# An LSTM recurrence on one core: the output gate multiplied last, into banks of its own, with a tangent of its own

## The chip, the core and the metric

The kernel runs on one core of one Trainium2 chip. The metric is the device time of one launch in microseconds (us). The engines are named as the profile names them: PE multiplies matrices, with PEld for the loading of its weights; DVE is the vector engine; ACT evaluates functions such as tanh; POOL is the general engine; SP starts the transfers. They run side by side and wait for one another by semaphores. PE writes its results into PSUM, eight banks of 512 fp32 columns; the other data lie in SBUF.

## The reference

The reference is a decoder of twelve blocks, each followed by a layer norm, over 16 sequences of 128 tokens and 128 channels, in fp32. Only the first block matters here. It runs an LSTM with 20 hidden units over the 128 tokens of each sequence, turns its outputs into positions and widths of a Gaussian window, and averages the input with these windows. The LSTM's step is a strict recurrence, in which `h` of one token is needed for the gates of the next:

```
xg = x @ W_ih.T + b_ih + b_hh
def step((h, c), xg_t):
    g = xg_t + h @ W_hh.T
    i, f, gg, o = split(g, 4)
    c = sigmoid(f) * c + sigmoid(i) * tanh(gg)
    h = sigmoid(o) * tanh(c)
```

## The kernel before

The program is one stream of instructions for each engine, in a fixed order that is written by hand; the engines meet only at semaphores. Nothing plans or reorders the work. The recurrence comes first, as 128 steps written out without a loop, and all 16 sequences go through a step together: the 20 hidden units lie on 20 partitions, the 16 sequences are columns. The eleven other blocks follow on all engines when the recurrence and the windows are done.

A sigmoid is computed as a tangent, sigmoid(z) = (tanh(z/2) + 1) / 2. The halves are folded into the weights of the three sigmoid gates ahead of the recurrence, so that one tanh instruction serves all four gates. The weights of `W_ih` and `W_hh` lie in the order i, f, o, g, 20 columns each.

A step goes round like this:

1. PE (L1438) waits for the hidden state `hid` and multiplies it with the four blocks of `W_hh`, adding to what the bank already holds. In fp32 the trace shows two matmul records for each gate, so eight in a step. The last one gives one increment to `gates_sum`.
2. ACT (L1461) waits for it and takes the tanh of all four gates at once, 20 partitions by 64 columns, from PSUM into `gates`.
3. DVE (L1476) forms (i+1)*g and (f+1)*c in one instruction on 32 columns, and (L1478) adds them to the new cell.
4. ACT (L1464) takes the tanh of the cell. DVE (L1481) multiplies it with (o+1) into `hid`, which releases PE.

Two banks (`gate_banks`) hold the gates of eight steps each. While one of them is in use, PE fills the other in the steps with k below 4 or from 8 to 11, one gate in each such step: the products of the inputs (L1420, two records) and the biases (L1423). They are issued behind the step's own matmuls. In each step PE also issues a small product (`musig`, L1428) from the hidden state of the step before.

Other work lies in the gaps. ACT sums absolute weights in the steps 16 to 23 (`abs_act`, L1265), directly behind the tanh of the cell. POOL prepares masks and rounds weights in pieces that wait for `hid_new`, one piece for each step (L1360 to L1395). SP's transfers run from the start of the kernel.

Of the kernel before, what the change touches and what calls it, by code (L numbers as in the profile page):

```python
# [25 lines left out]
ACT = mybir.ActivationFunctionType  # L26
ALU = mybir.AluOpType
AXX = mybir.AxisListType.X

BATCH, TOK, DIM, HEADS = 16, 128, 128, 16  # L30
# [4 lines left out]
LSTM_H, REG = 20, 5  # L35
# [19 lines left out]
class Columns:  # L55
# [9 lines left out]
    def __call__(self, name, of=0, width=None):  # L65
# [12 lines left out]
BIAS = Columns(("ih", 80), ("hh", 80), ("x0", 512), ("reg_out", 128), ("lin", 512), ("x1", 384),  # L78
               ("ff1_up", FF), ("ff1_down", 128), ("mlp_v", 128),
               ("self2_out", 128), ("x2", 512), ("mqa", 512), ("mqa_turned", 256), ("experts", EXPERTS * FF))  # L80
# [40 lines left out]
def decoder(nc, x_tok, x_T, ctx_tok, ctx_T, mask, mask_row, w_early, w_late, w_rest, bias, cols, rows,  # L121
            const, out, last=S_MOE):
    ctx = ExitStack()
    with ctx:
        def sb(name, shape, dt=F32):
            return ctx.enter_context(nc.sbuf_tensor(name, shape, dt))

        def sem(name):
# [9 lines left out]
        bias3 = sb("bias3", [128, 128 * BIAS_COLS], BF16)  # L138
        minus_round = sb("minus_round", [128, 1])
        plus_round = sb("plus_round", [128, 1])  # L140
        half_b = sb("half_b", [128, 128], BF16)
# [5 lines left out]
        ones_b = sb("ones_b", [128, 128], BF16)  # L147
# [5 lines left out]
        gates = sb("gates", [LSTM_H, 5, BATCH])  # L153
        prod = sb("prod", [LSTM_H, 2, BATCH])
        tanh_c = sb("tanh_c", [LSTM_H, BATCH])
        hid = [sb(f"hid{k}", [128, BATCH]) for k in range(2)]
# [9 lines left out]
        ps = [[ctx.enter_context(nc.psum_tensor(f"ps{s}_{k}", [128, 512], F32)) for k in range(4)]  # L166
              for s in range(2)]
# [3 lines left out]
        def cst(name):  # L171
            return C[:, CONST(name)]
# [23 lines left out]
        gates_sum = sem("gates_sum")  # L196
        gates_tanh = sem("gates_tanh")
        cell_new = sem("cell_new")
        cell_tanh = sem("cell_tanh")
# [1055 lines left out]
        def W_of(name, of=0, width=None):  # L1255
            return (WA if name in W_EARLY.at or name in W_LATE.at else WB)[:, name_cols(name, of, width)]
# [145 lines left out]

        STEPS, HALF = 16, 8
        gate_banks = [ps[0][1], ps[0][2]]
        ms_bank = ps[1][0]
        ms_all = arena[1][0:BATCH, 8832:9344].rearrange("p (t n) -> p t n", n=4)
        scan_t = arena[1][0:BATCH, 9344:10112].rearrange("p (n t) -> p n t", n=6)

        def lstm_pe(pe):
            pe.wait_ge(bias_rows, 48)  # L1410
            pe.wait_ge(const_b, 1)

            def bank(half):
                return gate_banks[half][0:LSTM_H, :].rearrange("p (t g b) -> p t g b", t=HALF, g=4)

            def inputs(it, half, gt):

                xs = xT_all[:, :, bass.ds(it * STEPS + half * HALF, HALF)].rearrange("p b t -> p t b")
                o = bank(half % 2)[:, :, gt, :]
                nc.tensor.matmul(o, W_of("ih")[:, 20 * gt:20 * gt + 20], xs, start=gt == 0, stop=False,  # L1420
                                 skip_group_check=True)
                for name in ("ih", "hh"):
                    nc.tensor.matmul(o, bias3[:, BIAS(name, 20 * gt, 20)],  # L1423
                                     (half_b if gt < 3 else ones_b)[:, :].rearrange("p (t b) -> p t b", t=HALF),
                                     start=False, stop=False, skip_group_check=True)

            def musig(g, h):
                return nc.tensor.matmul(ms_bank[0:BATCH, 4 * g:4 * g + 4], h, W_of("musig"), start=True, stop=True,  # L1428
                                        skip_group_check=True)

            for gt in range(4):
                inputs(0, 0, gt)
            for g in range(TOK):
                it, k = g // STEPS, g % STEPS
                h = hid[(k + 1) % 2][:, :]
                pe.wait_ge(hid_new, g + 1)
                for gt in range(4):
                    mm = nc.tensor.matmul(bank(k // HALF)[:, k % HALF, gt, :], W_of("hh")[:, 20 * gt:20 * gt + 20], h,  # L1438
                                          start=False, stop=True, skip_group_check=True)
                mm.then_inc(gates_sum, 1)  # L1440
                if g > 0:
                    musig(g - 1, h)
                if k < 4:
                    inputs(it, 1, k)
                elif HALF <= k < HALF + 4 and it + 1 < TOK // STEPS:
                    inputs(it, 2, k - HALF)
                if g == MEAN_AT:
                    mean_pe(pe)
            pe.wait_ge(hid_new, TOK + 1)
            musig(TOK - 1, hid[1][:, :]).then_inc(musig_sum, 1)  # L1450

            pe.wait_ge(scan_out, 2)
            nc.tensor.transpose(ps[0][1][:, 0:16], scan_t[:, 4, :], ident[0:16, 0:16])
            nc.tensor.transpose(ps[0][1][:, 16:32], scan_t[:, 5, :], ident[0:16, 0:16]).then_inc(scan_ps, 1)

        def lstm_act(act):
            for g in range(TOK):
                k = g % STEPS
                sums = gate_banks[k // HALF][0:LSTM_H, :].rearrange("p (t n) -> p t n", t=HALF)
                act.wait_ge(gates_sum, g + 1)  # L1460
                nc.scalar.activation(gates[:, 0:4, :].rearrange("p g b -> p (g b)"), sums[:, k % HALF, :],  # L1461
                                     ACT.Tanh).then_inc(gates_tanh, 1)
                act.wait_ge(cell_new, g + 1)
                nc.scalar.activation(tanh_c[:, :], gates[:, 4, :], ACT.Tanh, scale=0.5).then_inc(cell_tanh, 1)  # L1464
                if ABS_FROM <= g < ABS_FROM + 2 * len(TERN):
                    abs_act(act, g - ABS_FROM)
            act.wait_ge(scan_out, 1)
            nc.scalar.activation(scan_t[:, 3, :], scan_t[:, 3, :], ACT.Exp, scale=-1.0).then_inc(scan_exp, 1)

        def lstm_dve(dve):  # L1470
            dve.sem_inc(hid_new, 1)

            for g in range(TOK):
                dve.wait_ge(gates_tanh, g + 1)

                nc.vector.scalar_tensor_tensor(prod[:, :, :], gates[:, 0:2, :], 1.0, gates[:, 3:5, :], ALU.add, ALU.mult)  # L1476
                dve.drain()
                nc.vector.scalar_tensor_tensor(gates[:, 4, :], prod[:, 1, :], 0.5, prod[:, 0, :],  # L1478
                                               ALU.mult, ALU.add).then_inc(cell_new, 1)
                dve.wait_ge(cell_tanh, g + 1)  # L1480
                nc.vector.scalar_tensor_tensor(hid[g % 2][0:LSTM_H, :], gates[:, 2, :], 1.0, tanh_c[:, :],  # L1481
                                               ALU.add, ALU.mult).then_inc(hid_new, 1)
                if MEAN_FROM <= g < MEAN_FROM + 5:
                    mean_dve(dve, g - MEAN_FROM)
            dve.wait_ge(musig_sum, 1)
            z = ms_all[:, :, :]
            nc.vector.tensor_tensor(z, ms_bank[0:BATCH, :].rearrange("p (t n) -> p t n", n=4),
                                    R[0:BATCH, ROWS("mu_b")].unsqueeze(1).broadcast_to([BATCH, TOK, 4]), ALU.add)
            dve.drain()
            zc = z.rearrange("p t n -> p n t")  # L1490
            nc.vector.tensor_copy(scan_t[:, 3, :], zc[:, 3, :]).then_inc(scan_out, 1)
            nc.vector.tensor_scalar(scan_t[:, 0:3, :], zc[:, 0:3, :], 0.0, None, ALU.max)
            dve.drain()

            nc.vector.tensor_tensor(scan_t[:, 2, :], scan_t[:, 2, :], cst("step")[0:BATCH, :], ALU.mult)
            dve.drain()
            nc.vector.scalar_tensor_tensor(scan_t[:, 1, :], scan_t[:, 1, :], 1.0 / TOK, scan_t[:, 2, :], ALU.mult, ALU.add)
            dve.drain()
            nc.vector.tensor_tensor_scan(scan_t[:, 4, :], scan_t[:, 0, :], scan_t[:, 1, :], 0.0, ALU.mult, ALU.add)
            dve.drain()  # L1500
            nc.vector.tensor_scalar(scan_t[:, 4, :], scan_t[:, 4, :], -1.0, None, ALU.mult)
            dve.wait_ge(scan_exp, 1)

            nc.vector.tensor_scalar(scan_t[:, 5, :], scan_t[:, 3, :], 1.0, None, ALU.add)
            dve.drain()
            dve.sem_inc(scan_out, 1)
            dve.wait_ge(scan_ps, 1)
            nc.vector.tensor_copy(mu_cols[:, 0:2, :], ps[0][1][:, 0:32].rearrange("p (a b) -> p a b", a=2))
            dve.drain()
            nc.vector.scalar_tensor_tensor(mu_cols[:, 1, :], mu_cols[:, 1, :], -0.5, mu_cols[:, 1, :], ALU.mult, ALU.mult)  # L1510
            dve.drain()
            dve.sem_inc(scan_cols, 1)
# [1514 lines left out]
```

## Time and profile before

| what | value |
|---|---|
| median of 3 runs | 2310.85 us |
| lowest and highest | 2310.67 and 2315.17 us |
| span of the profiled execution, from first to last instruction | 2305.7 us |
| time of the profiled execution beside its span | not given; only the span is |
| TensorE's granted clock, mean over the span | 0.891 |

The span is one execution; the median of the runs lies 5.15 us above it. In the views an instruction is named by its engine, the line of the kernel and the tile that it writes; "idle before" is the time for which its engine had nothing to do ahead of it, and the arrow names the instruction whose end released it.

### The profile page before, as it was taken

What the parts mean: (1) busy time and instruction counts of PE and PEld (TensorE: products, weight loads), DVE (VectorE), ACT (ScalarE), POOL (GpSimd) and SP (SyncE); (2) the same over time, 40 slices, a digit from 0 to 9 for tenths busy, and PEclk for the clock granted to TensorE, in tenths of its full rate; (3) what the DMA queues carried; (4) which work ended last, traced back from release to release, by engine and by line L of the source; (5) the groups of instructions that cost most, each with busy time, mean ns of one, the idle gap of its engine ahead of it and who ended that gap; (6) DMA issues with size and microseconds to landing.
All of it is one profiled execution on the core that took longest, in us unless ns stands there. A gap on an engine that the chain in (4) does not pass through costs nothing.

```text
span 2305.7 us, 45150 instructions
## 1 busy us (share of the span) xinstructions
PE 1649.5 (72%) x14699; PEld 1055.1 (46%) x14699; DVE 1348.5 (58%) x4103; ACT 915.9 (40%) x2551; POOL 575.1 (25%) x965
## 2 busy tenths in 40 slices
PE   4443499477765565579777852138979999996998
PEld 3332355344433353445444521125547777774443
DVE  2333556466667756631675666756756666663776
ACT  2222444367531123224343433223336566563343
POOL 2321422111112222210122223431214434442010
PEclk9999999599977777789898975559999999997999
DMA  5000000000000000000002000000000000000000
GB/s 197 1 1 1 1 1 0 1 1 0 0 1 0 0 0 0 0 0 1 1 0 95 0 1 0 0 0 1 0 1 1 1 0 0 0 1 1 0 0 18
DMA packets 2926, 18.86 MB, mean 8 GB/s; under 512 B 1049, under 2 KB 1177, under 8 KB 1561
## 3 DMA queue, kind: packets, MB, share of 16 engines
q1 hardware_dynamic: 2842, 17.76, 2.1%
q8 instruction: 50, 0.82, 0.1%
q14 instruction: 34, 0.28, 0.0%
HBM read 16.64 MB, written 1.05 MB: 8 GB/s over the span
## 4 chain that ended last, share of the span: by engine, by line
PE 51%; issue 26%; DVE 7%; ACT 5%; POOL 5%; POOLq 4%; DVEq 2%; DMA 0%; ACTq 0%; SPq 0%
PE ps L2685 5%; PE ps L901 3%; PE ps L915 3%; PE ps L2250 3%; PE ps L2260 3%; PE ps L2274 3%; POOL arena L345 3%; PE ps L2229 3%; PE ps L2236 2%; PE ps L970 2%; PE ps L1438 2%; PE ps L2094 2%; PE ps L327 2%; PE ps L535 2%; PE ps L880 2%
## 5 line engine op out<-in xcount | busy, mean ns | idle before, releaser
L345 POOL TENSOR_TENSOR arena<-arena,C 128x1 f32<-128x1 f32 (+1 forms) x272 | 155.7, 574 | 810.8 <-DVE arena L356 499.0
L1060 DVE TENSOR_REDUCE arena<-ps 128x4 f32<-128x512 f32 x256 | 164.1, 686 | 90.1 <-PE ps L911 50.0
L2187 POOL TENSOR_TENSOR arena<-arena 128x512 f32<-128x512 f32 x128 | 132.7, 1042 | 234.3 <-DVE arena L2475 233.8
L436 POOL TENSOR_TENSOR arena<-arena,C 128x512 f32<-128x512 f32 x96 | 99.8, 1040 | 365.1 <-ACT arena L637 126.7
L1028 ACT ACTIVATE arena<-ps 128x512 f32<-128x512 f32 x256 | 132.2, 604 | 90.0 <-PE ps L927 90.0
L1438 PE MATMUL ps<-hid,WA 128*20 128x16 f32 x1024 | 57.3, 197 | 108.4 <-DVE hid L1481 108.4
L2685 PE MATMUL ps<-WA,arena 128*128 128x512 f32 x256 | 133.7, 604 | 0.4 <-ACT arena L2709 0.4
L2384 ACT ACTIVATE arena<-ps,arena 128x256 f32<-128x256 f32 x256 | 119.9, 478 | 11.9 <-issue 8.1
L2393 ACT COPY arena<-ps 128x512 f32<-128x512 f32 x128 | 69.1, 589 | 121.7 <-PE ps L2260 121.7
L1895 PE MATMUL ps<-C,arena 128*128 128x128 f32 x32 | 14.3, 469 | 133.2 <-ACT arena L1943 92.2
L2467 DVE TENSOR_REDUCE arena<-ps 128x2 f32<-128x512 f32 x128 | 82.5, 687 | 43.9 <-PE ps L2250 42.5
L1438 PEld LDWEIGHTS ps<-hid,WA 128*20 128x20 f32 x1024 | 43.7, 117 | 130.6 <-DVE hid L1481 130.6
L327 PE MATMUL ps<-bias,ones_b 128*128 128x128 bf16 (+1 forms) x352 | 103.1, 293 | 0.0
L535 PE MATMUL ps<-arena 32*128 32x512 f32 x256 | 53.6, 895 | 64.3 <-POOL arena L436 64.3
L360 DVE TENSOR_SCALAR x_all<-arena 128x128 f32 (+1 forms) x192 | 76.8, 400 | 26.8 <-POOL arena L345 26.3
L901 PE MATMUL ps<-arena 32*128 32x128 f32 x2048 | 77.6, 289 | 14.9 <-DVE arena L1086 11.1
L915 PE MATMUL ps<-arena 32*128 32x512 f32 x512 | 75.8, 663 | 16.8 <-DVE arena L1060 16.7
L2717 ACT ACTIVATE arena<-ps 128x256 f32<-128x256 f32 x128 | 49.1, 383 | 92.0 <-PE ps L327 92.0
L351 DVE BATCH_NORM_STATS2 arena<-arena 128x6 f32<-128x128 f32 (+1 forms) x208 | 73.8, 355 | 15.7 <-ACT arena L1962 2.9
L1476 DVE SCALAR_TENSOR_TENSOR prod<-gates 20x32 f32<-20x32 f32 x128 | 22.9, 179 | 102.0 <-ACT gates L1461 102.0
L901 PEld LDWEIGHTS ps<-arena 32*128 32x128 f32 x2048 | 67.0, 193 | 31.8 <-issue 20.0
L970 PE MATMUL ps<-arena 128*32 128x128 f32 x2048 | 77.8, 282 | 3.6 <-ACT arena L1028 2.7
(412 smaller groups left out, 4204.6 us busy)
## 6 DMA issues: line engine op xcount, KB each, us to landing
WA<-w_late SPq DMA_DIRECT2D x1, 4228.0 KB, 13.6
R<-rows SPq DMA_DIRECT2D x1, 1858.0 KB, 8.4
WA<-w_early SPq DMA_DIRECT2D x1, 1600.0 KB
WB<-w_rest SPq DMA_DIRECT2D x1, 1152.0 KB, 12.9
xT_all<-x_T SPq DMA_DIRECT2D x1, 1024.0 KB, 6.8
x_all<-x_tok SPq DMA_DIRECT2D x1, 1024.0 KB, 15.2
arena<-mask SPq DMA_DIRECT2D x1, 1024.0 KB
ctxT_all<-ctx_T SPq DMA_DIRECT2D x1, 1024.0 KB
```

Source lines behind the costliest of these rows:

```text
L327: return nc.tensor.matmul(out_ap, ones_b[:, :], bias3[:, BIAS(name, of, width)], start=False, stop=stop, skip_group_check=True)
L345: nc.gpsimd.tensor_tensor(v_(s, cols, "rstd", 0, n), v_(s, cols, "mv", 1, 2 * n - 1)[:, ::2] if n > 1 else v_(s, cols, "mv", 1, 1), cst("m ...
L436: return eng.tensor_tensor(heads(v_(s, ATT, dst, of, 512)), v_(s, ATT, src).unsqueeze(1).broadcast_to([128, 4, 128]), cst("tilemask").unsq ...
L901: mm = nc.tensor.matmul(ps[z][t][:, 128 * j:128 * j + 128], v_(z, ATT, "P", WIDE_Q + 128 * j, 128)[rows(t), :], v_(z, ATT, "kT")[rows(t), ...
L915: nc.tensor.matmul(ps[s][t][:, :], v_(s, ATT, "kT")[rows(t), :], v_(s, ATT, "P", WIDE_Q, 512)[rows(t), :], start=True, stop=False, skip_gr ...
L970: mm = nc.tensor.matmul(ps[s][2][PAD * j:PAD * (j + 1), t * 128:(t + 1) * 128], va[:, 4 * t + j, :], v_(s, ATT, "PT", 128 * (4 * t + j), 128),
L1028: nc.scalar.activation(v_(s, ATT, "PT", 512 * t, 512), ps[s][t][:, :], ACT.Exp, scale=SCALE).then_inc(pT_sb, 1)
L1060: red = nc.vector.tensor_reduce(v_(z, ATT, "m", 4 * t, 4), heads(ps[z][t][:, :]), AXX, ALU.max)
L1438: mm = nc.tensor.matmul(bank(k // HALF)[:, k % HALF, gt, :], W_of("hh")[:, 20 * gt:20 * gt + 20], h, start=False, stop=True, skip_group_ch ...
L2187: nc.gpsimd.tensor_tensor(p, p, v_(z, LAT, "rec", 4 * u + 2 * x, 2).unsqueeze(2).broadcast_to([128, 2, 256]), ALU.mult).then_inc(l_sub, 1)
L2384: nc.scalar.activation(P_of(z, u, x)[:, 256 * j:256 * j + 256], score_bank(u, x)[:, 256 * j:256 * j + 256], ACT.Exp, scale=-1.0, bias=v_(z ...
L2685: nc.tensor.matmul(o, v_(s, MOE, "xT"), WA[:, W_LATE("experts", FF * e, FF)], start=True, stop=False, skip_group_check=True)
```

## The change

PE multiplies the gates in the order i, f, g, o (`GATE_AT` finds their weights, which stay where they are). The first three go to the banks as before, now with 48 columns for a step. The output gate goes to two banks of its own, `out_banks`, which nothing else uses in the recurrence. The matmul of the third gate and that of the fourth give one increment each. ACT takes the tanh of the three gates behind the first increment, and that of the output gate behind the second in an instruction of its own, ahead of the cell's tanh. In `gates` the cell moves from place 4 to 3 and the output gate from 2 to 4, and DVE's operands follow.

```
+        out_banks = [ps[1][2], ps[1][3]]
+        GATE_AT = (0, 1, 3, 2)
...
-            def bank(half):
-                return gate_banks[half][0:LSTM_H, :].rearrange("p (t g b) -> p t g b", t=HALF, g=4)
+            def bank(half, gt):
+                if gt == 3:
+                    return out_banks[half][0:LSTM_H, 0:HALF * BATCH].rearrange("p (t b) -> p t b", t=HALF)
+                return gate_banks[half][0:LSTM_H, 0:3 * HALF * BATCH].rearrange("p (t g b) -> p t g b", t=HALF,
+                                                                                g=3)[:, :, gt, :]
+
+            def weights(name, gt):
+                return name, 20 * GATE_AT[gt], 20
...
-                o = bank(half % 2)[:, :, gt, :]
-                nc.tensor.matmul(o, W_of("ih")[:, 20 * gt:20 * gt + 20], xs, start=gt == 0, stop=False,
+                o = bank(half % 2, gt)
+                nc.tensor.matmul(o, W_of(*weights("ih", gt)), xs, start=gt in (0, 3), stop=False,
                                  skip_group_check=True)
                 for name in ("ih", "hh"):
-                    nc.tensor.matmul(o, bias3[:, BIAS(name, 20 * gt, 20)],
-                                     (half_b if gt < 3 else ones_b)[:, :].rearrange("p (t b) -> p t b", t=HALF),
+                    nc.tensor.matmul(o, bias3[:, BIAS(*weights(name, gt))],
+                                     (ones_b if gt == 2 else half_b)[:, :].rearrange("p (t b) -> p t b", t=HALF),
...
                 for gt in range(4):
-                    mm = nc.tensor.matmul(bank(k // HALF)[:, k % HALF, gt, :], W_of("hh")[:, 20 * gt:20 * gt + 20], h,
+                    mm = nc.tensor.matmul(bank(k // HALF, gt)[:, k % HALF, :], W_of(*weights("hh", gt)), h,
                                           start=False, stop=True, skip_group_check=True)
-                mm.then_inc(gates_sum, 1)
+                    if gt >= 2:
+                        mm.then_inc(gates_sum, 1)
...
-                act.wait_ge(gates_sum, g + 1)
-                nc.scalar.activation(gates[:, 0:4, :].rearrange("p g b -> p (g b)"), sums[:, k % HALF, :],
-                                     ACT.Tanh).then_inc(gates_tanh, 1)
+                at = k % HALF
+                act.wait_ge(gates_sum, 2 * g + 1)
+                nc.scalar.activation(gates[:, 0:3, :].rearrange("p g b -> p (g b)"),
+                                     gate_banks[k // HALF][0:LSTM_H, 48 * at:48 * at + 48], ACT.Tanh).then_inc(gates_tanh, 1)
+                act.wait_ge(gates_sum, 2 * g + 2)
+                nc.scalar.activation(gates[:, 4, :], out_banks[k // HALF][0:LSTM_H, 16 * at:16 * at + 16], ACT.Tanh)
                 act.wait_ge(cell_new, g + 1)
-                nc.scalar.activation(tanh_c[:, :], gates[:, 4, :], ACT.Tanh, scale=0.5).then_inc(cell_tanh, 1)
+                nc.scalar.activation(tanh_c[:, :], gates[:, 3, :], ACT.Tanh, scale=0.5).then_inc(cell_tanh, 1)
...
-                nc.vector.scalar_tensor_tensor(prod[:, :, :], gates[:, 0:2, :], 1.0, gates[:, 3:5, :], ALU.add, ALU.mult)
+                nc.vector.scalar_tensor_tensor(prod[:, :, :], gates[:, 0:2, :], 1.0, gates[:, 2:4, :], ALU.add, ALU.mult)
                 dve.drain()
-                nc.vector.scalar_tensor_tensor(gates[:, 4, :], prod[:, 1, :], 0.5, prod[:, 0, :],
+                nc.vector.scalar_tensor_tensor(gates[:, 3, :], prod[:, 1, :], 0.5, prod[:, 0, :],
                                                ALU.mult, ALU.add).then_inc(cell_new, 1)
                 dve.wait_ge(cell_tanh, g + 1)
-                nc.vector.scalar_tensor_tensor(hid[g % 2][0:LSTM_H, :], gates[:, 2, :], 1.0, tanh_c[:, :],
+                nc.vector.scalar_tensor_tensor(hid[g % 2][0:LSTM_H, :], gates[:, 4, :], 1.0, tanh_c[:, :],
```

## Rows read from the trace of the kernel before

**Rows 1.** The page, its first line.
```profile
span 2305.7 us, 45150 instructions
```

**Rows 2.** The chain of work that ended last, 95 to 107 us, shares by line.
```profile
by line: PE ps L1438 26.9%; ACT tanh_c L1464 14.9%; ACT gates L1461 12.9%; DVE gates L1478 11.5%; issue 11.5%; DVE hid L1481 11.5%; DVE prod L1476 10.4%; DVEq L1477 1.8%
```

**Rows 3.** Timeline of one step: start, duration in us, engine, line, operation, [idle before].
```profile
102.10 0.45 PE L1438 MATMUL ps<-hid,WA 128*20 128x16 f32 x8 [1.16 <-DVE hid L1481]
...
102.38 0.20 PE L1428 MATMUL ps<-WA,hid 128*16 128x4 f32 x2
102.58 0.21 ACT L1461 ACTIVATE gates<-ps 20x64 f32<-20x64 f32 x1 [0.73 <-PE ps L1438]
102.83 0.18 DVE L1476 SCALAR_TENSOR_TENSOR prod<-gates 20x32 f32<-20x32 f32 x1 [0.78 <-ACT gates L1461]
103.08 0.16 DVE L1478 SCALAR_TENSOR_TENSOR gates<-prod 20x16 f32<-20x16 f32 x1
103.28 0.21 ACT L1464 ACTIVATE tanh_c<-gates 20x16 f32<-20x16 f32 x1 [0.48 <-DVE gates L1478]
103.52 0.16 DVE L1481 SCALAR_TENSOR_TENSOR hid<-gates,tanh_c 20x16 f32<-20x16 f32 x1 [0.28 <-ACT tanh_c L1464]
...
103.74 0.45 PE L1438 MATMUL ps<-hid,WA 128*20 128x16 f32 x8 [1.16 <-DVE hid L1481]
```

**Rows 4.** Timeline at the recurrence's start and end, PE.
```profile
12.49 0.46 PE L1438 MATMUL ps<-hid,WA 128*20 128x16 f32 x8
...
224.51 0.21 PE L1428 MATMUL ps<-WA,hid 128*16 128x4 f32 x2 [1.17 <-DVE hid L1481]
```

**Rows 5.** Timeline of DVE, first and last of its three pauses.
```profile
76.75 0.16 DVE L1478 SCALAR_TENSOR_TENSOR gates<-prod 20x16 f32<-20x16 f32 x1 [0.43 <-issue]
...
182.72 0.16 DVE L1478 SCALAR_TENSOR_TENSOR gates<-prod 20x16 f32<-20x16 f32 x1 [0.42 <-issue]
```

**Rows 6.** Windows: length, busy us (x) of PE, PEld, DVE, ACT, POOL; PEclk, DMA share, GB/s.
```profile
14.00:40.00 26.00, 13.04 (x192) 8.68 (x192) 8.02 (x48) 6.63 (x31) 1.94 (x3) 1.00 0.85 282
40.00:60.00 20.00, 11.32 (x153) 7.73 (x152) 6.44 (x39) 8.32 (x40) 7.69 (x12) 1.00 0.00 1
...
200.00:225.00 25.00, 9.28 (x164) 6.77 (x162) 7.81 (x46) 6.41 (x30) 0.00 (x0) 1.00 0.00 1
```

**Rows 7.** Line 1438: durations in ns, min/median/max; first and last start.
```profile
L1438 PE MATMUL ps<-hid,WA x1024: 193/194/231, 12.5 to 223.1; 128*20 128x16 f32 x171
```

**Rows 8.** Windows of 10 ns, line 1438 alone: PE busy (matmuls running), PEld busy, PEclk.
```profile
102.48:102.49 0.01, 0.01 (x2) 0.00 (x0) 1.00 0.00 0
...
102.55:102.56 0.01, 0.00 (x0) 0.00 (x0) 1.00 0.00 0
```

**Rows 9.** ACT's groups that read PSUM: count | busy us, mean ns | idle before.
```profile
L2393 ACT COPY arena<-ps 128x512 f32<-128x512 f32 x128 | 69.1, 589 | 121.7 <-PE ps L2260 121.7
...
L1016 ACT COPY arena<-ps 128x128 f32<-128x128 f32 x48 | 12.7, 265 | 37.3 <-PE ps L327 37.3
```

**Rows 10.** Groups by line and shape, 12.3 to 224.9 us.
```profile
L1464 ACT ACTIVATE tanh_c<-gates 20x16 f32<-20x16 f32 x128 | 27.5, 215 | 62.9 <-DVE gates L1478 62.9
L1461 ACT ACTIVATE gates<-ps 20x64 f32<-20x64 f32 x128 | 27.2, 213 | 101.5 <-PE ps L1438 101.5
...
L1476 DVE SCALAR_TENSOR_TENSOR prod<-gates 20x32 f32<-20x32 f32 x128 | 22.9, 179 | 102.0 <-ACT gates L1461 102.0
...
L1360 POOL TENSOR_SCALAR maskadd<-arena 128x128 bf16<-128x128 int32 x16 | 10.3, 642 | 43.1 <-DVE hid L1481 43.1
```

**Rows 11.** Timeline of step 16, where ACT's Abs follows the cell's tanh.
```profile
40.03 0.21 ACT L1464 ACTIVATE tanh_c<-gates 20x16 f32<-20x16 f32 x1 [0.48 <-DVE gates L1478]
40.16 0.40 ACT L1265 ACTIVATE arena<-WA 128x256 f32<-128x256 f32 x1
40.28 0.16 DVE L1481 SCALAR_TENSOR_TENSOR hid<-gates,tanh_c 20x16 f32<-20x16 f32 x1 [0.28 <-ACT tanh_c L1464]
```

**Rows 12.** Timeline of a step in which PE fills the other bank.
```profile
106.15 0.39 PE L1423 MATMUL ps<-half_b,bias 128*20 128x128 bf16 x2
...
107.03 0.35 PE L1438 MATMUL ps<-hid,WA 128*20 128x16 f32 x5 [0.49 <-DVE hid L1481]
```

More of the change, by code:

```diff
@@ L1458, in lstm_act @@
                 k = g % STEPS
-                sums = gate_banks[k // HALF][0:LSTM_H, :].rearrange("p (t n) -> p t n", t=HALF)
-                act.wait_ge(gates_sum, g + 1)
-                nc.scalar.activation(gates[:, 0:4, :].rearrange("p g b -> p (g b)"), sums[:, k % HALF, :],
-                                     ACT.Tanh).then_inc(gates_tanh, 1)
+                at = k % HALF
[4 more added lines that the diff above has]
+                nc.scalar.activation(gates[:, 4, :], out_banks[k // HALF][0:LSTM_H, 16 * at:16 * at + 16], ACT.Tanh)
                 act.wait_ge(cell_new, g + 1)
-                nc.scalar.activation(tanh_c[:, :], gates[:, 4, :], ACT.Tanh, scale=0.5).then_inc(cell_tanh, 1)
+                nc.scalar.activation(tanh_c[:, :], gates[:, 3, :], ACT.Tanh, scale=0.5).then_inc(cell_tanh, 1)
                 if ABS_FROM <= g < ABS_FROM + 2 * len(TERN):
```

## The prediction

> **What bounds the kernel now.** I read the page first, for the span: 2305.7 us [rows 1]. Its shares of busy time are means over many stages and price nothing here. The edit touches only the recurrence at the start, so I read the chain of waits in that stretch next. There it goes round through three engines and nothing else: PE matmul, ACT gates tanh, DVE two operations, ACT cell tanh, DVE hidden state, PE again [rows 2]. The timeline of one step shows the same ring with times: first matmul at 102.10, gates tanh at 102.58, products at 102.83, cell at 103.08, cell tanh at 103.28, hidden state at 103.52, next step's first matmul at 103.74 [rows 3]. A step is thus 1.64 us. The recurrence runs from its first recurrent matmul at 12.49 to the first matmul after the last step at 224.51, 212.0 us for 128 steps [rows 4]. Three pauses of DVE, 0.42 to 0.43 each and 53 us apart, are part of that [rows 5]; without them a step is (212.0 - 1.3) / 128 = 1.646. What leaves this ring is worth its length times 128; what lies beside it is worth nothing. TensorE's granted clock is 1.00, its 2.4 GHz level, all through [rows 6], so these matmul times hold for the next version as well: it gives PE the same matmuls in a shorter step.
>
> **The change, part by part.**
>
> *The three other gates are released before the output gate.* A step has 8 matmul records for 4 gates, two each, and ACT waits for the eighth. The reader sees 0.45 us from first start to last end [rows 3] and a median of 0.194 for one [rows 7]: (0.45 - 0.194) / 7 = 0.0366 us between starts, so two matmuls are 0.073. Counting what runs in slices of 10 ns gives it a second time: only the last two of the eight are left from 102.48 on, and none from 102.55 [rows 8], 0.07 with the slice's width as the error. I take 0.072, between 0.060 and 0.075. Ends of matmuls are modelled, but only the difference matters and it comes from starts; ACT begins 0.03 behind the modelled end of the eighth, and I keep that lag behind the sixth.
>
> *The gates tanh is 48 columns wide and no longer 64.* ACT rows that read PSUM: 512 columns 589 ns, 128 columns 265 [rows 9], so a column costs 0.84 ns and sixteen 13 ns. The least that the rows allow is nothing, since the 16-column cell tanh (from SBUF) takes 215 ns against 213 for 64 columns from PSUM [rows 10]. I take 0.013, from 0 to 0.013. DVE waits for exactly this instruction, so it comes off the ring.
>
> *The output gate's tanh, added, 128 times.* Its price lies between 0.173 us (213 ns less 48 columns at 0.84) and 0.215. It is costed at nothing, and this is the cover: after the gates tanh ACT sits idle 0.48 us until the cell [rows 3]. In time from the start T of the gates tanh, the cell tanh starts at T + 0.70 now and T + 0.69 after. An ACTIVATE queued behind another starts before the other's record ends: the Abs behind the cell tanh begins at 40.16 where that one ran from 40.03 to 40.24 [rows 11]. The eighth matmul is through 0.072 after the sixth. So the new tanh can run from about T + 0.11 to T + 0.33 at its dear price, 0.36 us ahead of need. Without the cover its whole 0.17 to 0.215 would be paid. Queued behind it on ACT are the cell tanh and, in steps 16 to 23, the Abs, which begins behind the cell tanh as before. DVE's hidden state reads the new output, but waits for the cell tanh, which ACT finishes later.
>
> *The second increment of the semaphore and the second wait.* PE gives one more increment per step, on a matmul that it issues anyway; the question is whether an increment holds what follows. Today's increment sits on the eighth matmul. That one starts at 102.10 + 0.45 - 0.194 = 102.356, and the next matmul at 102.38 [rows 3], 0.024 to 0.034 later by the rounding, no more than the usual spacing. So it holds nothing visible, and I take 0, with one slot of 0.037 as the upper end. The Trainium skill (TensorE: Matmul & The Clock Gate, section "The cost: per-tile semaphore tail") says that increments of closely spaced matmuls serialize at about 26.3 ns each. As an estimate from that page, one on the ring in each step would be 128 x 26.3 ns = 3.4 us, and the time 2303.3 us; by the trace's row it is nothing.
>
> *The rest.* The input matmuls of the output gate go to other banks, contiguous there, and the strides of the other three shrink. They are PE work in the gap: in such a step the last ends at 106.15 + 0.39 = 106.54, and the next step's first starts at 107.03 [rows 12]. A step shorter by 0.085 leaves 0.40 of these 0.49 us. The index changes in DVE's operands change no shape. POOL is paced by the steps; its longest regular piece is 0.642 [rows 10], under half a step, and from 200 us on it has nothing left [rows 6]. The loads: the DMA share is 0.85 until 40 us and 0.00 behind that [rows 6], the Abs in step 16, which needs four of them, begins directly behind the cell tanh [rows 11], and the whole recurrence arrives there only 1.4 us earlier. A late load there would cost at most that once. ACT's stream grows, and DVE has its three pauses of 0.43 [rows 5]; if ACT gained three such pauses outside its idle time, 1.3 us would go. None is seen on ACT now: all idle time ahead of its two tangents ends with PE and with DVE [rows 10]. I take 0.
>
> *Sum.* 0.072 + 0.013 = 0.085 us per step, x 128 = 10.9 us. With the bounds: 0.060 x 128 = 7.7 at the least, 0.088 x 128 = 11.3 at the most, and 1.3 less than either if the pauses come. After the recurrence all else hangs on its end and moves up as a whole. The profiled execution has a span of 2305.7, which becomes 2294.8; the median of the runs shown, 2310.85, is 5.15 above the span, and with the same 5.15 the forecast is 2299.9, rounded to 2300.0.
>
> **Rivals.**
>
> 1. *An increment holds PE or the ring by one matmul slot.* For it: the change puts one in mid-stream, which no row shows. Against: the spacing behind today's increment [rows 3]. Price 0.0366 x 128 = 4.7 us of the gain; time 2304.6.
>
> 2. *ACT is not released earlier.* If the results of the first six matmuls become visible only as the stream behind them drains, the third gate's increment comes with the fourth's. Against: nothing directly, as the trace has no increment in the middle of a batch; for it, the modelled ends leave the true completion unseen. Only the narrower tanh remains, 1.7 us: 2309.2.
>
> 3. *Slower: the ACTIVATE queued directly behind the gates tanh holds back that one's release to DVE.* It would sit where DVE waits for the gates [rows 10]. Against: in step 16 the Abs runs into the cell tanh, and DVE's next operation still starts 0.25 behind the cell tanh's start, as in a step without it, 0.24 [rows 3, 11]. What is not seen is such a pair with a wait between. The price if the release came only with the end of the added tanh: 0.11 to 0.20 more per step against a gain of 0.085; it decides from 0.085 on. At 0.20 the loss is (0.20 - 0.085) x 128 = 14.7, and the time 2325.6; at 0.11 it is 2314.0.
>
> **How the numbers follow.** The forecast's mechanism stands on measured spacings and a wide cover: 0.82, its own range 2297 to 2303.5 from the bounds and the pauses, with some 1.5 us for the scatter between executions (two of the three shown lie 0.2 us apart, the third 4.3 above). Rival 1 has 0.06, rival 2 0.07, rival 3 0.05. Of this kernel 0.2 per cent, 4.6 us, is about what a measurement can tell from no change, so faster is anything under 2306.2: forecast and rival 1 together, 0.88. Rival 2 is the same, 0.07; rival 3 mostly slower, 0.05. The range of 8 in 10 reaches from 2296 to rival 1's time and its scatter, 2306: it leaves out rivals 2 and 3 and little of the forecast's tail.
>
> **What would show it.** A right step: a step of 1.56 us in the timeline; gates tanh of 20x48 near 200 ns, beginning about 0.41 (now 0.48) after the step's first matmul; a new 20x16 ACTIVATE that overlaps it and is over before the products are; the cell tanh still released by DVE and 0.24 to 0.25 ahead of the hidden state. The recurrence would end near 213.6 and not 224.5, with the stages behind it as long as before. Rival 1 shows as wider spacing behind the sixth matmul, rival 2 as an unchanged 0.48, rival 3 as a longer stretch from the gates tanh to the products than the 0.25 of now. The prediction is wrong if the cell tanh's wait names the added ACTIVATE instead of DVE, or if the steps shrink and a later stage grows by the same amount.

## The result, and the profile after

The changed kernel takes 2303.62 us (median of 6 runs, 2297.27 to 2305.3) against 2312.11 for the kernel before (6 runs, 2308.81 to 2315.17): a ratio of 0.9958, with a 95% interval of 0.9945 to 0.997. By the ratio that is 9.7 us or 0.42 per cent faster; the two medians lie 8.5 us apart. The forecast was a gain of 10.9 us and a time of 2300.0.

The timeline of one step after, in the columns of [rows 3] (the lines have moved: L1446 is the recurrent product, L1436 the small product `musig`, L1470 the tanh of three gates, L1473 that of the output gate, L1475 that of the cell; L1487, L1489 and L1492 are DVE's products, cell and hidden state):

```profile
96.27 0.45 PE L1446 MATMUL ps<-hid,WA 128*20 128x16 f32 x8 [1.08 <-DVE hid L1492]
...
96.55 0.19 PE L1436 MATMUL ps<-WA,hid 128*16 128x4 f32 x2
96.69 0.20 ACT L1470 ACTIVATE gates<-ps 20x48 f32<-20x48 f32 x1 [0.67 <-PE ps L1446]
96.79 0.16 ACT L1473 ACTIVATE gates<-ps 20x16 f32<-20x16 f32 x1
96.92 0.18 DVE L1487 SCALAR_TENSOR_TENSOR prod<-gates 20x32 f32<-20x32 f32 x1 [0.70 <-ACT gates L1470]
97.17 0.16 DVE L1489 SCALAR_TENSOR_TENSOR gates<-prod 20x16 f32<-20x16 f32 x1
97.37 0.21 ACT L1475 ACTIVATE tanh_c<-gates 20x16 f32<-20x16 f32 x1 [0.42 <-DVE gates L1489]
97.61 0.16 DVE L1492 SCALAR_TENSOR_TENSOR hid<-gates,tanh_c 20x16 f32<-20x16 f32 x1 [0.28 <-ACT tanh_c L1475]
...
97.83 0.45 PE L1446 MATMUL ps<-hid,WA 128*20 128x16 f32 x8 [1.09 <-DVE hid L1492]
```

The step is 1.56 us (1.64 before). Two legs of the ring are shorter, and no other: first matmul to the gates' tanh 0.42 for 0.48, and that tanh to DVE's products 0.23 for 0.25. The added tanh overlaps the one ahead of it and is over at 96.95, while the cell's tanh is still released by DVE, at 97.37. PE's train of eight matmuls takes 0.45 us as before.

The groups by line and shape over the recurrence, 12.3 to 216 us, answer to [rows 10]:

```profile
L1475 ACT ACTIVATE tanh_c<-gates 20x16 f32<-20x16 f32 x128 | 27.4, 214 | 54.6 <-DVE gates L1489 54.6
L1470 ACT ACTIVATE gates<-ps 20x48 f32<-20x48 f32 x128 | 25.5, 199 | 93.1 <-PE ps L1446 93.1
...
L1487 DVE SCALAR_TENSOR_TENSOR prod<-gates 20x32 f32<-20x32 f32 x128 | 23.0, 180 | 92.1 <-ACT gates L1470 92.1
...
L1489 DVE SCALAR_TENSOR_TENSOR gates<-prod 20x16 f32<-20x16 f32 x128 | 21.0, 164 | 10.6 <-issue 1.3
L1473 ACT ACTIVATE gates<-ps 20x16 f32<-20x16 f32 x128 | 20.2, 158 | 0.0
```

Idle time ahead of the gates' tanh fell from 101.5 to 93.1, ahead of the products from 102.0 to 92.1; that is where the gain shows. Of the added 20.2 us of ACT work some 12 overlap the tanh ahead of it, and the other 8.3 came out of ACT's idle time ahead of the cell's tanh, 62.9 to 54.6, whose releaser is the same. The added tanh's own idle time is 0.0: it never waits by itself.

The timeline at the recurrence's start and end, as in [rows 4]:

```profile
12.23 0.46 PE L1446 MATMUL ps<-hid,WA 128*20 128x16 f32 x8
...
214.47 0.21 PE L1436 MATMUL ps<-WA,hid 128*16 128x4 f32 x2 [1.09 <-DVE hid L1492]
```

The recurrence takes 202.24 us for 212.02, so 9.8 us less. That is the whole of the 9.7 us that the ratio gives. The spans of the two profiles differ by less, 2305.7 and 2302.0, which the fourth experiment below takes up.

### The profile page after: what moved, and what is told of

Its sections match the earlier page's. It is cut to its first block, busy times and chain, and to the rows that moved or that the text cites. A ratio compares the mean times of both kernels' runs of the same rounds, so it can differ in the third digit from the quotient of the medians.

```text
span 2302.0 us, 45278 instructions
## 1 busy us (share of the span) xinstructions
PE 1661.6 (72%) x14699; PEld 1066.9 (46%) x14699; DVE 1347.9 (59%) x4103; ACT 923.0 (40%) x2679; POOL 575.0 (25%) x965
## 4 chain that ended last, share of the span: by engine, by line
PE 51%; issue 25%; DVE 7%; ACT 5%; POOL 5%; POOLq 3%; DVEq 2%; DMA 0%; ACTq 0%; SPq 0%
PE ps L2696 5%; PE ps L901 3%; PE ps L915 3%; PE ps L2261 3%; PE ps L2271 3%; PE ps L2285 3%; POOL arena L345 3%; PE ps L2240 3%; PE ps L2247 2%; PE ps L970 2%; PE ps L2105 2%; PE ps L1446 2%; PE ps L327 2%; PE ps L880 2%; PE ps L535 1%
## 5 line engine op out<-in xcount | busy, mean ns | idle before, releaser
L1446 PE MATMUL ps<-hid,WA 128*20 128x16 f32 x1024 | 57.3, 197 | 98.7 <-DVE hid L1492 98.7
L2395 ACT ACTIVATE arena<-ps,arena 128x256 f32<-128x256 f32 x256 | 119.9, 478 | 11.9 <-issue 8.1
L1906 PE MATMUL ps<-C,arena 128*128 128x128 f32 x32 | 14.5, 475 | 132.4 <-ACT arena L1954 92.3
L1446 PEld LDWEIGHTS ps<-hid,WA 128*20 128x20 f32 x1024 | 43.7, 116 | 120.9 <-DVE hid L1492 120.9
L1923 PE MATMUL ps<-C,arena 128*128 128x128 f32 x128 | 33.6, 431 | 65.4 <-ACT arena L1954 51.4
```

The costliest lines, as they stand in the source:

```text
L1446: mm = nc.tensor.matmul(bank(k // HALF, gt)[:, k % HALF, :], W_of(*weights("hh", gt)), h, start=False, stop=True, skip_group_check=True)
L2395: nc.scalar.activation(P_of(z, u, x)[:, 256 * j:256 * j + 256], score_bank(u, x)[:, 256 * j:256 * j + 256], ACT.Exp, scale=-1.0, bias=v_(z ...
```

## The experiments

The mean distances below are taken between starts of consecutive instructions, over the steps 2 to 31 of each quarter of 32 steps. One of DVE's pauses lengthens its step by 0.35 us, since 0.07 of the idle time shown ahead of it is there in every step; a quarter with one pause has 0.012 in its mean step for it (0.35 / 30). The median step has none: 1.644 us before, 1.567 after. The first quarter, in part of which the transfers still run [rows 6], is not used for them.

**1. The narrower tanh and the own banks, without the early release.** All of the change but one: ACT waits for the fourth gate.

```
-                act.wait_ge(gates_sum, 2 * g + 1)
+                act.wait_ge(gates_sum, 2 * g + 2)
```

> The changed kernel, but ACT takes the tangent of the three gates only behind the fourth gate's increment. Theory (the gain is the two matmul slots that no longer stand ahead of the tangent, plus the narrower tangent): from the step's first matmul to the three-gate tangent 0.48 us again instead of 0.42, the step 1.63 us, and 0.0625 x 128 = 8.0 us lost against the changed kernel: the recurrence about 210 us, the time about 2310. Rival (the gain comes from something else, such as banks of its own or the shorter tangent): the leg stays near 0.42, and the time near 2302 to 2304.

Measured: 2312.29 us against 2314.09 before, ratio 0.9993 (0.9983 to 1.0002), so 1.6 us less than before by the ratio, with an interval that reaches to no change, and some 8 us more than the changed kernel (0.9993 less 0.9957, of 2314). Two rows of its timeline:

```profile
101.30 0.45 PE L1446 MATMUL ps<-hid,WA 128*20 128x16 f32 x8 [1.15 <-DVE hid L1492]
...
101.78 0.20 ACT L1470 ACTIVATE gates<-ps 20x48 f32<-20x48 f32 x1 [0.74 <-PE ps L1446]
```

The first leg is back at 0.48, the mean step at 1.645 (before 1.657, changed 1.579). The early release is worth 0.067 us a step, the narrower tanh 0.012 to 0.014, and 128 x 0.013 = 1.7 us is what this kernel keeps. Banks of their own bring nothing by themselves that these steps show: from the hidden state's start to the tanh it is 0.704, against 0.702 before.

**2. What one gate's matmuls are worth.** The kernel before, with one gate's recurrent product fewer in each quarter.

```
-                for gt in range(4):
+                for gt in range(4 - g // 32):
                     mm = nc.tensor.matmul(...
```

> The kernel before, with the recurrent product of all four gates in the first 32 steps, of three in the next 32, then of two, then of one; the products left out are missing from the gates. One tangent of 64 columns and one increment on the last matmul throughout. If each matmul slot is worth the spacing of 0.0366 us: first matmul to tangent 0.48, 0.41, 0.33, 0.26 us. If a gate's pair is worth only the 0.0625 that the changed kernel gained on this leg: 0.48, 0.42, 0.36, 0.29. If the increment in mid-stream costs the 0.01 by itself, three gates with the increment on the last matmul give 0.41 here.

Measured, the first matmul and the 64-column tanh in steps with six, four and two matmul records (eight: [rows 3]):

```profile
89.14 0.38 PE L1438 MATMUL ps<-hid,WA 128*20 128x16 f32 x6 [1.17 <-DVE hid L1481]
...
89.56 0.21 ACT L1461 ACTIVATE gates<-ps 20x64 f32<-20x64 f32 x1 [0.67 <-PE ps L1438]
...
140.57 0.31 PE L1438 MATMUL ps<-hid,WA 128*20 128x16 f32 x4 [1.17 <-DVE hid L1481]
...
140.92 0.21 ACT L1461 ACTIVATE gates<-ps 20x64 f32<-20x64 f32 x1 [0.60 <-PE ps L1438]
...
195.53 0.25 PE L1438 MATMUL ps<-hid,WA 128*20 128x16 f32 x2 [1.17 <-DVE hid L1481]
...
195.81 0.21 ACT L1461 ACTIVATE gates<-ps 20x64 f32<-20x64 f32 x1 [0.54 <-PE ps L1438]
```

The leg goes 0.48, 0.42, 0.35, 0.28. The means from the hidden state's start to the tanh are 0.702 (the kernel before), 0.637, 0.570 and 0.503: 0.066 for each gate, not 0.073. With three gates and the only increment on the last matmul, 0.637 is, within 0.001, what the changed kernel shows (0.637) with an increment in mid-stream and a gate behind it. So the increment costs nothing, and the missing 0.006 a step is the size of the slot.

**3. What stands behind the increment.** The changed kernel by quarters: as it is; without the recurrent product of the output gate; with the output gate ahead of g and one increment on g; with the output gate's product issued twice.

```
+        PE_GATES = ((0, 1, 2, 3), (0, 1, 2), (0, 1, 3, 2), (0, 1, 2, 3, 3))
+        INCS = ((2, 3), (2,), (3,), (2, 4))
...
+                for n, gt in enumerate(PE_GATES[g // 32]):
                     mm = nc.tensor.matmul(...
+                    if n in INCS[g // 32]:
```

> The changed kernel by quarters of 32 steps: as it is; without the output gate's recurrent matmul (left out, one increment); with the output gate ahead of g, so that four gates stand ahead of the only increment; with the output gate's matmul issued twice behind g (so its product counts double). Theory (only what stands ahead of the third gate's increment counts): first matmul to three-gate tangent 0.42, 0.42, 0.48, 0.42 us. Rival (matmuls queued behind the increment delay ACT's release by the missing 0.01 per step): 0.42, 0.41, 0.48 and 0.43 or more.

Measured, hidden state's start to the three-gate tanh in quarters two, three and four: 0.637, 0.704, 0.637, against 0.637 of the changed kernel. Two rows of the last quarter, with ten matmuls:

```profile
199.05 0.51 PE L1453 MATMUL ps<-hid,WA 128*20 128x16 f32 x10 [1.02 <-DVE hid L1499]
...
199.47 0.20 ACT L1477 ACTIVATE gates<-ps 20x48 f32<-20x48 f32 x1 [0.67 <-PE ps L1453]
```

The rows show the tanh start 0.42 behind the first matmul, while the train itself runs to 0.51. No matmul, two or four behind the increment make no difference; the gate moved ahead of it costs 0.067.

**4. The changed kernel again,** unchanged, for the total.

> The changed kernel, as it is, for a narrower interval and a second profile. The recurrence alone lost 9.8 us in the first pair of profiles, and that is all the change does: ratio 0.9957, time 9.8 us below before. The stages behind the recurrence took 2081.4 us in the profile before and 2087.5 in that after. If this is scatter between executions, it will lie between these two or near them again without order, and the ratio at 0.9957; if the change lengthens them (the rival), the ratio is near 0.998 and they again take 6 us more than those of before.

Measured: 2303.8 against 2314.37, ratio 0.9957 (0.9943 to 0.997). From the start of the last hidden state to the end of the span, the profiles have: before 2081.4; changed kernel 2087.8 and, here, 2085.4; the other seven profiled kernels, whose code behind the recurrence computes the same, 2083.4 to 2089.9. The kernel of experiment 2, which has the old layout, has 2085.0. So 2081.4 was the shortest of ten executions, and the later stages scatter by some 4 us to either side; with the ratio at 0.9957 and not 0.998, nothing is left for the rival. It also shows in the time: the changed kernel's run of 2303.87 has a span of 2302.0, 1.9 less, and in every run for which both figures are on record, of either kernel, the time is 1.7 to 1.9 us above the span. With 1.9 around the span of before, its profiled execution took about 2307.6, below all six runs.

**5. How much cover the added tanh has.** The changed kernel, with the output gate's tanh once, left out (an old value stays), once with three more into a spare tile, once with seven more.

```
+                n = (1, 0, 4, 8)[g // 32]
+                if n:
                     nc.scalar.activation(gates[:, 4, :], ...
+                for j in range(n - 1):
+                    nc.scalar.activation(spare[:, j, :], ...
```

> The changed kernel, with the output gate's tangent once in the first 32 steps, left out in the next 32 (the output gate then keeps an old value), and followed by three and by seven further ones into a spare tile in the last two quarters. Theory (it is covered): steps of 1.566 in the first three quarters; three-gate tangent to DVE's products 0.23 with and without it. With starts about 0.07 apart, three more end near T + 0.50 (T: start of the three-gate tangent), ahead of the cell's tangent at T + 0.69; seven more end near T + 0.80 and hold it by 0.05 to 0.2 us a step. Rival (the ACTIVATE queued behind holds the first one's release): the second quarter is faster than the first by 0.05 us a step or more, the third slower than both.

Measured: steps of 1.648 in the second quarter, of 1.578 in the third and fourth. The second quarter holds two pauses, one of DVE as elsewhere and one of ACT of 0.28 us; its median step is 1.626, against 1.567. Rows of the second and of the fourth:

```profile
90.18 0.16 DVE L1494 SCALAR_TENSOR_TENSOR gates<-prod 20x16 f32<-20x16 f32 x1
90.44 0.21 ACT L1480 ACTIVATE tanh_c<-gates 20x16 f32<-20x16 f32 x1 [0.54 <-DVE gates L1494]
...
196.70 0.16 ACT L1476 ACTIVATE gates<-ps 20x16 f32<-20x16 f32 x1
196.77 0.56 ACT L1478 ACTIVATE spare<-ps 20x16 f32<-20x16 f32 x7
...
197.08 0.16 DVE L1494 SCALAR_TENSOR_TENSOR gates<-prod 20x16 f32<-20x16 f32 x1
197.28 0.21 ACT L1480 ACTIVATE tanh_c<-gates 20x16 f32<-20x16 f32 x1
```

Seven more tangents, 0.067 apart, just fit: the last ends at 197.33 and the cell's tanh starts at 197.28, 0.20 behind the cell as ever. My expectation of a delay for seven was wrong, since it let the cell's tanh wait for the end of the record ahead of it. The products start 0.23 behind the gates' tanh with no, one, four or eight tangents queued there: rival 3 is excluded. What I had not expected is the second quarter: less work, and a longer step. There the cell's tanh starts 0.26 behind the cell and not 0.20. With its ACTIVATE gone, the wait for the fourth gate stood ahead of the cell's tanh together with the wait for the cell.

**6. Is it the second wait?** The changed kernel with one more wait, for something long done, in three of four places.

```
+                if 32 <= g < 64:
+                    act.wait_ge(gates_sum, 2 * g + 2)
                 act.wait_ge(cell_new, g + 1)
+                if 64 <= g < 96:
+                    act.wait_ge(gates_sum, 2 * g + 2)
...
+                if g >= 96:
+                    dve.wait_ge(gates_tanh, g + 1)
                 dve.wait_ge(cell_tanh, g + 1)
```

> The changed kernel with one more wait, for something long done, by quarters of 32 steps: none; on ACT ahead of the wait for the new cell; on ACT behind the wait for the new cell; on DVE ahead of the hidden state's wait. In the run with the output gate's tangent left out, two waits stood ahead of the cell's tangent and the cell's tangent came 0.07 us later behind the cell. Theory (a second wait ahead of one instruction costs 0.07 on that engine when it is behind the release): steps 1.579, 1.65, 1.65, 1.65 us, or the old value in that order in which the long satisfied wait can be passed early. Rival (it was the missing ACTIVATE, not the wait): 1.579 in all four.

Measured: steps of 1.639, 1.578 and 1.645 in the quarters two to four, each with one pause; the medians are 1.625, 1.567 and 1.633. A second and a fourth quarter's step, and then the records of a kind that only quarters with a second wait have, by line (durations in ns, first and last start):

```profile
90.50 0.16 DVE L1493 SCALAR_TENSOR_TENSOR gates<-prod 20x16 f32<-20x16 f32 x1
90.75 0.21 ACT L1479 ACTIVATE tanh_c<-gates 20x16 f32<-20x16 f32 x1 [0.48 <-DVE gates L1493]
...
201.52 0.21 ACT L1479 ACTIVATE tanh_c<-gates 20x16 f32<-20x16 f32 x1 [0.42 <-DVE gates L1493]
201.84 0.16 DVE L1498 SCALAR_TENSOR_TENSOR hid<-gates,tanh_c 20x16 f32<-20x16 f32 x1 [0.35 <-ACT tanh_c L1479]
...
L1476 ACTq EVENT_SEMAPHORE  x32: 17/17/17, 64.3 to 115.1; - x32
L1478 ACTq EVENT_SEMAPHORE  x32: 17/17/17, 116.1 to 165.0; - x32
```

It is the wait. Written ahead of the wait that matters, a satisfied one costs 0.06 us on ACT (cell to its tanh 0.257 for 0.197) and 0.07 on DVE (cell's tanh to the hidden state 0.318 for 0.247, without the pause). Written behind it, tried on ACT alone, it costs nothing (0.197). That is the other way round than I had expected: I took the satisfied wait to be passed early when it comes first. In the changed kernel each of the three tangents has one wait, so the change avoids this price; had the second wait been put ahead of the cell's, most of the gain would have gone, 128 x 0.06 = 7.7 us. Why the order decides can be read from the last two rows: the wait that is written second has a record of its own on the sequencer (L1476 in the second quarter, the wait for the cell; L1478 in the third, the satisfied one). In the second quarter this record starts 0.195 behind the cell, where the tanh otherwise starts, and the tanh follows 0.062 later. In the third it starts 0.61 ahead of the tanh, in ACT's idle time.

**7. Where the cell's tanh reads from.** In the groups above, 16 columns take 214 ns from SBUF and 158 from PSUM. The changed kernel by quarters: as it is; without the tanh's scale of 0.5 (left out); the cell in a free PSUM bank only (the old cell stays in SBUF); the cell in both, written twice by DVE.

```
-                nc.scalar.activation(tanh_c[:, :], gates[:, 3, :], ACT.Tanh, scale=0.5).then_inc(cell_tanh, 1)
+                nc.scalar.activation(tanh_c[:, :], gates[:, 3, :] if g < 64 else cell_bank, ACT.Tanh,
+                                     scale=1.0 if 32 <= g < 64 else 0.5).then_inc(cell_tanh, 1)
```

> The changed kernel by quarters of 32 steps: as it is; the cell's tangent without its scale of 0.5 (left out, so its values differ); the new cell written to a PSUM bank and read from there (the old cell in SBUF then stays stale); the same with DVE writing the cell a second time, to SBUF, behind the first. In the changed kernel the 16-column tangent from PSUM takes 158 ns and the 16-column tangent from SBUF 214. Theory (the source memory makes it): tangent 214, 214, 158, 158 ns; cell to cell tangent unchanged at 0.20; step 1.579, 1.579, 1.52, 1.52 us. Rival a (the scale makes it): 214, 158, 214, 214. Rival b (158 is only the record of an instruction queued behind another): 214 in all four. Rival c (DVE writes PSUM more slowly): the cell's instruction grows from 164 ns by what the tangent gains.

```profile
L1476 ACT ACTIVATE tanh_c<-gates 20x16 f32<-20x16 f32 x64 | 13.7, 214 | 27.1 <-DVE gates L1491 27.1
L1476 ACT ACTIVATE tanh_c<-ps 20x16 f32<-20x16 f32 x64 | 11.1, 173 | 27.7 <-DVE ps L1491 27.7
L1491 DVE SCALAR_TENSOR_TENSOR ps<-prod 20x16 f32<-20x16 f32 x64 | 11.0, 172 | 5.1 <-issue 0.4
L1491 DVE SCALAR_TENSOR_TENSOR gates<-prod 20x16 f32<-20x16 f32 x64 | 10.5, 163 | 5.1 <-issue 0.4
```

These are its groups by line and shape. The 64 tangents from SBUF, with the scale and without it, have one mean, 214 ns, and the steps of both quarters are alike (1.567 in the median): the scale is not the cause, and rival a is out. From PSUM the tanh takes 173 ns, 41 less; the last 15 of the 56 are not the source's. The 158 is seen only on a tangent queued directly behind another, as rival b has it; whether that makes the 15 was not tried. DVE's write to PSUM costs 9 ns more, so rival c holds for a fifth of the gain. Steps in the quarters two to four: 1.578, 1.545, and 1.534 with the double write (no pause in that quarter).

**8. A version with both.** The cell goes to PSUM for its tanh, and behind that to SBUF for the next step.

```
+                nc.vector.scalar_tensor_tensor(cell_bank, prod[:, 1, :], 0.5, prod[:, 0, :],
+                                               ALU.mult, ALU.add).then_inc(cell_new, 1)
+                nc.vector.scalar_tensor_tensor(gates[:, 3, :], prod[:, 1, :], 0.5, prod[:, 0, :], ALU.mult, ALU.add)
```

> A version on top of the changed kernel: DVE writes the new cell to a PSUM bank for its tangent and once more to SBUF, behind it, for the next step. If the source memory makes the tangent short and DVE's write costs the same: 0.056 x 128 = 7.2 us less than the changed kernel, the recurrence 195 us, the time about 2296, ratio to before 0.9925. If DVE's write to PSUM takes back what ACT gains, or the second write delays the hidden state: 2303, the ratio of the changed kernel, 0.996.

Measured: 2298.65 us, ratio 0.9933 (0.992 to 0.9947) to the kernel before, beside 0.9957 of the changed kernel on the same chip: 5.2 us less by the medians, with intervals that overlap slightly, though the five runs of one lie all below the five of the other. By the traces the recurrence is 4.8 us shorter than in the second profile of the changed kernel. Of that, 128 x 0.034 = 4.3 are the steps without a pause (1.533 for 1.567), mostly the tanh's 41 ns less DVE's 9. The other 0.5 comes from pauses: after the first quarter one of 0.35 us and two of 0.07 lengthen steps in this trace, and not three of 0.35. The second write fits into DVE's wait for the tanh:

```profile
103.11 0.17 DVE L1490 SCALAR_TENSOR_TENSOR ps<-prod 20x16 f32<-20x16 f32 x1
103.20 0.15 DVE L1492 SCALAR_TENSOR_TENSOR gates<-prod 20x16 f32<-20x16 f32 x1
103.32 0.17 ACT L1476 ACTIVATE tanh_c<-ps 20x16 f32<-20x16 f32 x1 [0.43 <-DVE ps L1490]
103.52 0.16 DVE L1494 SCALAR_TENSOR_TENSOR hid<-gates,tanh_c 20x16 f32<-20x16 f32 x1 [0.16 <-ACT tanh_c L1476]
```

## Why the prediction was right, and where its sizes were off

*The ring.* Right. The gain of the recurrence, 9.8 us by the traces, is the gain of the kernel, 9.7 and 0.43 per cent of 2314 = 9.9 by the runs. The stages behind it only moved up.

*The clock.* The prediction reads TensorE's granted clock as 1.00, its 2.4 GHz level, all through the recurrence [rows 6]. That reading does not stand. The trace of the kernel before has its first record of the clock at 278 us and the changed kernel's first trace at 268; ahead of it the view shows 1.00 for want of a record, and the mean of 0.891 counts it in as 1.00. The second profile of the changed kernel (experiment 4) has records there: a rise to 1.00 at 11.9 us, during the matmuls of the first step, and a fall to 0.50, the 1.2 GHz level, at 15.3, before which PE was busy for 0.47 us of the microsecond shown. Its windows in the columns of [rows 6], and the first matmul and the gates' tanh of a step ahead of the fall and of the one behind it:

```profile
14.00:15.00 1.00, 0.47 (x11) 0.29 (x10) 0.39 (x3) 0.21 (x1) 0.00 (x0) 1.00 1.05 435
17.00:18.00 1.00, 0.58 (x8) 0.24 (x6) 0.46 (x3) 0.21 (x1) 0.00 (x0) 0.50 1.04 439
...
14.80 0.37 PE L1446 MATMUL ps<-hid,WA 128*20 128x16 f32 x8 [0.53 <-DVE hid L1492]
...
15.16 0.20 ACT L1470 ACTIVATE gates<-ps 20x48 f32<-20x48 f32 x1 [0.60 <-PE ps L1446]
...
16.30 0.45 PE L1446 MATMUL ps<-hid,WA 128*20 128x16 f32 x8 [0.43 <-DVE hid L1492]
...
16.73 0.20 ACT L1470 ACTIVATE gates<-ps 20x48 f32<-20x48 f32 x1 [0.67 <-PE ps L1446]
```

At 1.00 the train takes 0.37 and its starts lie 0.025 apart; at 0.50 it takes 0.45 and they lie 0.033 apart. The trains of the kernel before take 0.45 throughout, with 0.033, so its recurrence ran at the pace of the lower level, as the changed kernel's did. That is why the matmul times held for the next version, and the slot of a gate measured here belongs to that pace. At the upper level it would be 2 x 0.025 = 0.050, an estimate from these rows.

*The early release, 0.072 predicted.* The mechanism is shown by experiments 1 and 3, the size is 0.066: this is the term that was mis-sized, by 128 x 0.006 = 0.8 us. The step that failed is the division of the train into seven equal gaps, (0.45 - 0.194) / 7. In the step of [rows 3] the matmuls of L1438 that run are counted in slices of 10 ns, as in [rows 8]:

```profile
102.14:102.15 0.01, 0.01 (x1) 0.01 (x2) 1.00 0.00 0
102.15:102.16 0.01, 0.01 (x2) 0.01 (x3) 1.00 0.00 0
...
102.24:102.25 0.01, 0.01 (x4) 0.01 (x3) 1.00 0.00 0
102.25:102.26 0.01, 0.01 (x5) 0.01 (x4) 1.00 0.00 0
```

The second starts 0.05 behind the first, at 102.10, and the fifth another 0.10 behind the second. By the traces the first gap is 0.053 and each of the other six 0.033; so the pair at the end of the train is 0.067, which is what experiment 2 measures, and the mean of all seven is too much. The prediction's second reading, 0.07 from the ends in [rows 8], was right within its error. The bounds of 0.060 to 0.075 held it.

*The narrower tanh, 0.013.* Measured 0.014: 213 to 199 ns, and the leg to the products from 0.245 to 0.231.

*The added tanh costs nothing.* Right, with more cover than I had reckoned: its record is 158 ns, below the 173 to 215 that I gave it, and there is room for seven more. The 173 that I took from the price of a column is what experiment 7 shows for 16 columns from PSUM that stand alone.

*The second increment costs nothing.* Right: the same leg with an increment in mid-stream and with one on the last matmul (experiment 2). The Trainium skill (TensorE: Matmul & The Clock Gate, section "The cost: per-tile semaphore tail") gives each increment 26.3 ns in the tail behind a batch of tiles packed into the array; here ACT waits for the first of two increments, and 26.3 ns do not appear on its leg (0.637 either way). The 2303.3 us that went by the page's figure lie nearer to the median than my 2300.0, but by accident. The time alone does not tell the forecast from rival 1 either (2304.6); the leg does. Rival 1 is excluded, and rival 2 with it (0.42 and not 0.48).

*The rest.* In the steps that fill the other bank PE still waits 0.42 us for the hidden state (0.40 predicted, [rows 12]); DVE has its three pauses, in the steps 38, 70 and 102 of both kernels, though they are 53 us apart before and 50.5 after: they go with the step and not with the time. Ahead of ACT, where I took none, there is one: in step 18 (counted from 0, as the others) the gates' tanh starts 0.14 us late, behind a train of matmuls as long as ever, and it does so in each kernel with the new order, by 0.07 to 0.16. What makes it is open. In step 26 PE starts 0.38 us late before and 0.46 after. These two take 0.2 us from the 128 x 0.078 = 10.0 by which the other steps are shorter, which leaves the 9.8.

*The total.* The sum was made against a span that was the shortest of its kind, and the 5.15 us that I put around it are 1.9 in truth; since the same amount was taken off and put on, this cancelled. The forecast of 2300.0 is 3.6 below the median: 1.3 is the median of before, 2310.85 in three runs and 2312.11 in six, 1.1 the gain (10.9 for 9.8), and the other 1.2 is within the scatter of the runs.

## What to carry to other kernels

In a serial ring of small instructions, release the consumer on the operands that the next link needs and let the late operand's work run in the gap: it is worth exactly the slots that leave the front, here 0.066 us for a gate, and it is worth them in every step. Size such slots by leaving work out by degrees and reading the slope, or from the gap at the place in the train that is cut off; the mean gap of the whole train gave 0.073. Check the clock of a view against the spacing of the matmuls before building on it. Give every instruction on the ring a single wait, and when there must be two, write the one that comes last first (shown here on ACT).

## What the runs showed of the hardware that was not expected

- A wait for something long done, written ahead of the decisive wait of the same instruction, costs 0.06 us on ACT and 0.07 on DVE; written behind it, on ACT, nothing. The wait that is written second is a record of its own on the sequencer.
- A tanh of 20x16 takes 214 ns from SBUF and 173 from PSUM (where one queued directly behind another takes 158), while DVE's write of the same tile costs 172 ns to PSUM and 163 to SBUF.
- Eight tangents of 16 columns queued behind one another start 0.067 us apart, and an ACTIVATE released meanwhile starts before the last record ends.
- Eight records of a train, 128x20 weights by 128x16 in fp32, start 0.033 us apart at a granted clock of 0.50 and 0.025 at 1.00, with a longer first gap of 0.053 and 0.042. Where a trace has no record of the clock, the view shows 1.00.
